# Last-in-step q product on TensorE, later scans, and a 128x512 product moved from VectorE to GpSimd in a graph layer

### What does this kernel compute?

```python
m    = concat([x[dst], x[src], edge_attr @ W_e + b_e]) @ W_pre + b_pre
s1   = segment_sum(m, dst);  s2 = segment_sum(m * m, dst)
mean = s1 / degc[:, None]
std  = sqrt(relu(s2 / degc[:, None] - mean * mean) + EPS)
mx, mn = segment_max(m, dst), segment_min(m, dst)       # 0 where a node has no edge
aggr = concat([mean, std, mx, mn])
out  = concat([x, aggr, aggr * amplification, aggr * attenuation]) @ W_post + b_post
x    = layernorm(x + out @ W_lin + b_lin)
```

### Which lines change?

Three things. TensorE's `pQ` product moves to the end of the step, behind `pY`. ScalarE writes `SQ` at the head of the next step, and both scans come one step later (LAG_SCAN = 2); the variance follows one step later at the end of VectorE's step, while `pT` keeps its lag of 5. The product `MU = SS * 1/degree` leaves VectorE: GpSimd does it at the head of its step and then gathers three groups ahead; before, GpSimd's loop held gathers only. The output store moves behind the first part of ScalarE's step, and masks are loaded one step ahead instead of two.

```diff
-LAG_Q, LAG_MEAN, LAG_VAR, LAG_STD, LAG_TT, LAG_STORE = 1, 2, 3, 4, 5, 6
+LAG_Q, LAG_SCAN, LAG_MEAN, LAG_VAR, LAG_STD, LAG_TT, LAG_STORE = 1, 2, 3, 3, 4, 5, 6
...
+AHEAD_MASK = 1
+AHEAD_GATHER = 3
@@ gpsimd
-                gather(Turn(0, SLOTS - 1))
-                with pool.Fori(1, NG // SLOTS) as r:
...
+                def step(i):
...
+                    t = i.back(LAG_MEAN)
+                    if t.within(NG):
+                        after(pool, sums_done, t)
+                        after(pool, t_done, t.back(SLOTS))
+                        nc.gpsimd.tensor_tensor(MU[t.slot][:, :], SS[t.slot][:, :], EM[t.slot][:, :, 0], ALU.mult).then_inc(mean_done, 1)
+                    t = i.back(-AHEAD_GATHER)
+                    if t.within(NG):
+                        gather(t)
+                run(pool, FULL0, FULL1, TOTAL, step)
@@ vector
-                    t = i.back(LAG_MEAN)
-                    if t.within(NG):
-                        after(dve, sums_done, t)
-                        after(dve, t_done, t.back(SLOTS))
-                        V.tensor_tensor(MU[t.slot][:, :], SS[t.slot][:, :], EM[t.slot][:, :, 0], ALU.mult).then_inc(mean_done, 1)
...
-                    t = i.back(LAG_Q)
+                    t = i.back(LAG_SCAN)
                     before = t.back(1)
...
+                        after(dve, mean_done, t.back(SLOTS))
...
+                    v = i.back(LAG_VAR)
+                    if v.within(NG):
+                        after(dve, mean_done, v)
+                        after(dve, m2_done, v)
+                        V.tensor_tensor(VV[v.slot][F:P, :], MU[v.slot][F:P, :], VV[v.slot][F:P, :], ALU.subtract).then_inc(var_done, 1)
@@ tensor: the block of LAG_Q moves from behind L903 to behind L932
+                        mm(pQ[:, :], QW[:, :], XT[t.slot][:, :], start=True, stop=True).then_inc(q_done, 1)
@@ scalar: the block of SQ moves from behind the XN copies to the head of the step
+                    t = i.back(LAG_SCAN)
+                    if t.within(NG):
+                        after(act, sums_done, t.back(SLOTS))
+                        after(act, q_done, t)
+                        own_wait()
+                        A(SQ[t.slot][0:F, :], pQ[0:F, :], ACT.Copy)
+                        A(SQ[t.slot][F:P, :], pQ[F:P, :], ACT.Square).then_inc(sq_done, 1)
```

More of the change, by code:

```diff
@@ L138, in build @@
     TOTAL = NG + LAG_OUT
-    FULL0, FULL1 = 20, (NG - 2 - AHEAD) // SLOTS * SLOTS
+    FULL0, FULL1 = 20, (NG - 2 - AHEAD_GATHER) // SLOTS * SLOTS
     ctx = ExitStack()
@@ L402, in _ @@
                 load_masks(Turn(0, 0))
-                load_masks(Turn(0, 1))
                 def tables(i):
@@ L444, in step @@
                             load_indices(t)
-                    t = i.back(-AHEAD)
+                    t = i.back(-AHEAD_MASK)
                     if t.within(NG):
@@ L520, in _ @@
                                         pattern=[[0, G]], channel_multiplier=-1).then_inc(s_ident, 1)
-                for g in range(1, SLOTS - 1):
+                for g in range(1, AHEAD_GATHER):
                     gather(Turn(0, g))
@@ L527, in _ @@
                 last.then_inc(digits_made, 1)
-                gather(Turn(0, SLOTS - 1))
-                with pool.Fori(1, NG // SLOTS) as r:
[L530 to L534, removed]
+                def step(i):
+                    if i.value is None and i.number == LAG_MEAN:
+                        pool.wait_ge(digits_made, 2)
+                        pool.wait_ge(s_ident, 9)
+                    t = i.back(LAG_MEAN)
[7 more added lines that the diff above has]
+                run(pool, FULL0, FULL1, TOTAL, step)
             @block.vector
@@ L774, in step @@
                                         ALU.mult).then_inc(z_done, 1)
[L775 to L778, removed]
                     if c.within(NG):
@@ L904, in step @@
                         last.then_inc(xn_turned, 1)
[L905 to L910, removed]
                     t = i
@@ L934, in step @@
                         last.then_inc(y_done, 1)
+                    t = i.back(LAG_Q)
+                    if t.within(NG):
+                        after(pe, xt_copied, t)
+                        after(pe, attr_in, t.back(t.slot % 2), 16)
+                        after(pe, maxes_done, t.back(1))
+                        mm(pQ[:, :], QW[:, :], XT[t.slot][:, :], start=True, stop=True).then_inc(q_done, 1)
                     if i.value is None:
@@ L999, in step @@
                         A(R[t.slot][:, :, SC:ROW], esc_t[:, bass.ds(t.number, 1), :, :].rearrange("p o k c -> p (o k) c"), ACT.Copy).then_inc(packed, 1)
+                    t = i.back(LAG_OUT)
+                    if t.within(NG) and t.slot % 2 == 0:
+                        n = t.number
+                        at = t.number * (G * F) if isinstance(t.number, int) else act.snap(t.number * (G * F))
+                        after(act, o_done, t.back(-1))
+                        from_ = OS[:, t.slot:t.slot + 2, :, :].rearrange("p s k f -> p (s k) f")
+                        if not isinstance(n, int) or n < NG - 2:
+                            act.dma_start(dram(out, at, [[F, P], [P * F, 2 * K], [1, F]]), from_).then_inc(o_stored[t.slot], 32)
+                        else:
+                            act.dma_start(dram(out, n * G * F, [[F, P], [P * F, K + LAST_TILES], [1, F]]),
+                                         from_[:, 0:K + LAST_TILES, :]).then_inc(o_stored[t.slot], 16)
+                            act.dma_start(dram(out, (n * G + (K + LAST_TILES) * P) * F, [[F, LAST_ROWS], [1, F]]),
+                                         from_[0:LAST_ROWS, K + LAST_TILES, :]).then_inc(o_stored[t.slot], 16)
                     t = i.back(LAG_Y)
@@ L1006, in step @@
                         A(XNT[t.slot][:, 1, :, :].rearrange("p a b -> p (a b)"), pN[:, 1, :], ACT.Copy).then_inc(xn_copied, 1)
[L1007 to L1013, removed]
                     t = i
```

### What did one profiled run look like?

How to read it: one execution, slowest core, us unless ns; L and a number is a source line. 1 busy time by engine, 2 the same in 40 slices (tenths; PEclk the granted TensorE clock), 3 DMA queues, 4 the chain that set the end, 5 groups by cost and what they waited for, 6 DMA issues and landing times. The chain is left out here.

```text
span 886.1 us, 31793 instructions
## 1 busy us (share of the span) xinstructions
PE 720.7 (81%) x9961; PEld 557.0 (63%) x9962; DVE 784.6 (89%) x1346; ACT 686.3 (77%) x1669; POOL 487.1 (55%) x472
## 2 busy tenths in 40 slices
PE   1457888888888888898889888888888889888874
PEld 1244566666666666666666666666666666666763
DVE  8878989999999999999999999999999999999753
ACT  0026668888888888888888888888888888888665
POOL 7966676657457457546645745744754755640000
PEclk9878999999999999999999999999999999999998
DMA  2234697988978878888788887898888888876352
GB/s 60 92 87 132 146 192 164 205 180 178 180 178 180 176 171 194 177 163 195 172 169 183 177 180 166 187 180 177 177 181 169 187 177 171 192 173 110 75 112 54
DMA packets 290132, 142.27 MB, mean 161 GB/s; under 512 B 267807, under 2 KB 267935, under 8 KB 290083
## 3 DMA queue, kind: packets, MB, share of 16 engines
q1 hardware_dynamic: 222820, 103.15, 54.4%
q0 software_dynamic: 16464, 25.72, 13.9%
q10 hardware_dynamic: 50800, 12.80, 6.2%
HBM read 114.67 MB, written 26.89 MB: 160 GB/s over the span
## 5 line engine op out<-in xcount | busy, mean ns | idle before, releaser
L498 POOL DMA_INDIRECT XA<-in_x,idx x392 | 436.7, 1114 | 303.2 <-DMA idx<-in_src 182.4
L890 PE MATMUL pT<-RM,MM 128*64 128x192 f32 x1568 | 200.4, 333 | 10.9 <-DVE Z L781 10.9
L890 PE MATMUL pT<-RF,MU 128*64 128x192 f32 x1568 | 199.1, 331 | 0.0
L932 PE MATMUL pY<-WN,shared 128*64 128x64 f32 x3136 | 113.0, 225 | 80.0 <-ACT shared L1006 80.0
L798 DVE TENSOR_TENSOR_SCAN MM<-EM,MM,pQ 128x512 f32<-128x512 bf16 x98 | 125.4, 1279 | 51.0 <-ACT SQ L1013 33.7
L932 PEld LDWEIGHTS pY<-WN,shared 128*64 128x64 f32 x3136 | 99.4, 138 | 93.7 <-ACT shared L1006 93.7
L890 PEld LDWEIGHTS pT<-RF,MU 128*64 128x64 f32 x1568 | 117.1, 140 | 14.0
L903 PE MATMUL pN<-ident,shared_x 128*128 128x128 f32 x784 | 107.0, 280 | 22.0 <-DVE shared_x L809 19.8
L803 DVE TENSOR_TENSOR_SCAN SS<-EM,SS,SQ 128x512 f32<-128x512 bf16 x98 | 123.3, 1258 | 0.0
L890 PEld LDWEIGHTS pT<-RM,MM 128*64 128x64 f32 x1568 | 108.3, 139 | 23.9 <-issue 12.0
L903 PEld LDWEIGHTS pN<-ident,shared_x 128*128 128x128 f32 x784 | 83.9, 141 | 42.1 <-DVE shared_x L809 35.2
(11 more groups left out here) (212 smaller groups left out, 1012.9 us busy)
## 6 DMA issues: line engine op xcount, KB each, us to landing
EM<-mask_scratch SPq DMA_DIRECT2D x98, 512.0 KB, 4.8
win_all<-row_scratch SPq DMA_DIRECT2D x784, 29.8 KB
row_scratch<-R SPq DMA_DIRECT2D x98, 136.0 KB, 6.0
XT<-in_edge_attr POOLq DMA_DIRECT2D x49, 256.0 KB, 5.8
shared_x<-in_x SPq DMA_DIRECT2D x48, 256.0 KB
out<-shared ACTq DMA_DIRECT2D x48, 256.0 KB
XA<-in_x,idx POOLq DMA_INDIRECT x392
idx<-in_src SPq DMA_DIRECT2D x25, 8.0 KB, 2.0
```

The source lines that it names most:

```text
L498: pool.indirect_dma_start(out=XA[t.slot][:, k, :], out_offset=None, in_=x[:, :], in_offset=bass.IndirectOffsetOnAxis(ap=idx[:, t.slot, k:k ...
L890: mm(T[at:at + HALF, k, 0:3 * F], of[t.slot][:, k * P + at:k * P + at + HALF], w[:, :, :].rearrange("p a b -> p (a b)"), start=(k % (K // ...
L932: last = mm(pY[at:at + HALF, q * F:(q + 1) * F], XNT[n.slot][:, u, q, at:at + HALF], w[:, :], start=(q == 0 and u == 0), stop=(q == K - 1 ...
```

### How long did it take before?

| what | value |
|---|---|
| median of the runs | 887.78 us |
| profiled execution, its own time / its span | 888.14 us / 886.1 us |
| busy: DVE, PE, ACT, POOL | 784.6 (89%), 720.7 (81%), 686.3 (77%), 487.1 us (55%) |
| granted TensorE clock, mean | 0.977 of full speed |
| DVE busy from 300 to 700 us | 369.45 of 400.00 us |
| POOL busy from 300 to 700 us | 237.04 of 400.00 us |

### What was predicted before the run?

VectorE set the 8.06 us step; afterwards three chains near 7.5 us (TensorE, the max scan loop, GpSimd) would give about 7.75 us, 0.3 us less over some 85 steps, 26 us: 862 us, range 840 to 890 us.

### Faster or slower?

Change in run time: +9.1%.

The changed kernel takes 967.21 us (median, 964.03 to 971.96) against 887.33 us before: a ratio of 1.0905, 95% interval 1.0843 to 1.0967. It is 9% slower, where 862 us had been forecast.

A forecast was written before the change was run, and what follows sets the result against it.

The forecast's parts named there:

- VectorE would be relieved of the 0.6 to 0.68 us product and of the 0.47 us wait for SQ: VectorE, steady step: without the MU product and the wait ahead of the max scan, it alone could step in about 7.0 us.
- TensorE would stay at 7.2 to 7.5 us: TensorE, each step: 7.2 us of work, plus some 0.3 us of pY's wait for the XN copies, so 7.5 us.
- the loop of max scan, pQ, pT and Z: New loop through TensorE and VectorE: max scan frees pQ, then pT, then VectorE's Z to next max scan; 7.4 us plus semaphores.
- The ramps stay as they are: Ramps outside some 85 steady steps: no change there, the 26 us gain coming from the steady steps.
- GpSimd would need 1.2 us or a little more for the product and 7.2 to 7.8 us a step: GpSimd, each step: gathers and half an attribute load about 5.5 us, plus product and index wait, 7.2 to 7.8 us.
- Three chains near 7.5 us: TensorE, the new loop and GpSimd, waiting on each other: about 7.75 us a steady step, 0.3 us less.
- The strongest way to the other side: GpSimd's product late behind gathers and index wait, slowing or slowed by VectorE: 8.3 us a step, about 905 us; slower, chance 0.18.

### Why was the prediction wrong?

The prediction took 887 us down to 862 us, from a steady step of 8.06 us to 7.75 us. The kernel came out at 967 us, with a steady step of 8.75 us.

**The main cause: the GpSimd product, which costs 97 us on top of an order that alone gains 16 us.** With the new order and the product left on VectorE the kernel took 870.4 us, against 886.5 us for the kernel before, measured beside it. With the product on GpSimd it took 967.2 us. The 97 us have two halves, taken out one after the other.

**First half, 49 us: the product stood in GpSimd's queue behind a wait that had been slack.** Once in four steps GpSimd waits for its gather indices, which SyncE loads only when all four gathers before have landed, and behind eight window loads (5.08 us at 509.39 us). Before, the queue held only gathers that ran ahead, and 182.4 us of that wait were slack. (With the product on VectorE the new order took 870.4 us with the index waits and 873.0 us without them, so they cost nothing where only gathers stand behind them.) In the changed kernel the wait holds back a product that ScalarE's square reads within about a step. In one of the worst cases the square waited 3.29 us, TensorE 3.81 us, its clock fell to 0.51, and pQ took 2.08 instead of 1.12 us. With the indices loaded one group at a time and earlier, and nothing else changed, the kernel took 918.5 us, and 20 waits of that square, 45.2 us together, were gone.

**Second half, 48 us: the product took back from VectorE more than it had relieved it of.** The variance, one-hot and row sum, each with two inputs in SBUF, were held up while GpSimd read SBUF. In the changed kernel these and the sum scan grew by 68.6 us in all; the product had been 66.9 us. With the indices and the attribute load both out of the way the variance took 1.63 us instead of 0.69 in the mean, and the kernel 916.1 us. VectorE then loses 0.94 us a step for the 0.68 us taken off, and the step is 8.20 us long where it is 7.74 us with the product on VectorE; the rest of that difference goes with waits for the late variance, on ScalarE (60.8 instead of 9.1 us over the whole span) and behind it on TensorE. A GpSimd product whose result nobody reads, with the true one back on VectorE, gave 925.0 us; number patterns in its place, which read nothing, gave 873.0 us. The Trainium skill states this rule in "SBUF — State Buffer", section "Who interferes with whom": a VectorE instruction with two SBUF inputs contends with a GpSimd instruction that reads SBUF, and not with one that only writes it. These two runs agree: with the product that reads the kernel takes 52.0 us more than with the patterns that only write, and with the patterns 2.6 us more than with neither, 0.3 per cent.

**Point by point.**

- *VectorE would be relieved of the 0.6 to 0.68 us product and of the 0.47 us wait for SQ.* The second came true: the max scan has no idle time before it. The first did not: this is the step that failed in the sum. The product was counted as gone from VectorE, when it was only executed elsewhere at VectorE's cost, and it returned as 0.7 to 1 us of longer operations a step in the mean. (VectorE's idle time was also read too small: it was 30.5 us in the 400 us, and 23.4 us is only the part ahead of the max scan.)
- *TensorE would stay at 7.2 to 7.5 us, and the loop of max scan, pQ, pT and Z at 7.4 us.* At full clock this was borne out: with the product left on VectorE a steady step was 7.63 to 7.93 us. What was missed is the loop in the ramp, when the rest of the pipeline is empty. TensorE idles 2.0 to 2.7 us ahead of pQ, the granted clock is 0.66 in the mean, pQ takes 2.04 us and the pT products nearly 5, and the loop takes 10.23 us. That is in the changed kernel from about 57 to 150 us, and for a shorter time with the order alone. The 16th max scan came 31.7 us later than before in the changed kernel, and 16.4 us later with the order alone, which gained 28 us from there to its last one. "The ramps stay as they are" was wrong.
- *GpSimd would need 1.2 us or a little more for the product and 7.2 to 7.8 us a step.* The product takes 1.3 us when nothing is in its way, so the length was nearly right. The index wait was put into this sum as an average, a fourth of it per step. This term failed too, in its form and not in its size: 54.1 us of such waits over 98 steps is 0.55 us a step, about what had been added. But it comes whole, in one step of four, ahead of a product that has only part of a step of slack, and that step lasts 9.1 to 13.6 us.
- *Three chains near 7.5 us would settle at 7.75 us.* The mean distance between max scans was 8.86 us (52.0 to 911.2 us, 97 steps) instead of 7.98 before. The 7.74 us of the new order without the product is no support for the 7.75 us: there VectorE still does the product and is busy for 387.6 of 400 us, so that the agreement is luck.
- *The strongest way to the other side* named this: the product late behind gathers and index wait, and slowed by or slowing VectorE, 905 us. The mechanism was right, its chance of 0.18 and its size were too small: both halves happened at once, and the falling clock was not in it.

What stays open: by how much the two halves depend on each other (they were taken out in one sequence, not in both), and the division of the 36 us that the product alone cost in the old order. It was not tried to start the product beside VectorE operations that read PSUM, such as the max scan, which one product in the trace left at its 1.25 us.

### What carries over to other kernels?

Before an elementwise product is moved from VectorE to GpSimd, list the VectorE operations with two SBUF inputs that will run beside it: here they grew by 0.7 to 1 us a product in the mean, and the product had relieved VectorE of 0.68 us. Then look at what already waits in the queue it joins: a wait that was slack for prefetches becomes a stall for a result that another engine reads within a step, and it counts whole, not as an average. And where a reordering makes a serial loop through TensorE, price that loop once at full clock and once at half.

### What did the runs show of the hardware?

- GpSimd and VectorE take turns, in both directions. A GpSimd product that began during VectorE's node scaling took 1.84 instead of 1.3 us, and the 0.69 us variance behind it 1.67 us, ending 0.54 us after the product. Having begun first did not save the other side: in the old order a one-hot that began 0.60 us before the product took 2.46 instead of 0.745 us, and the product its usual 1.30 us.
- A VectorE operation with one input in PSUM was not held up: the max scan of 514.39 us, beside a GpSimd product, took 1.25 us, and none of the changed kernel's 98 max scans took more than 1.28 us. The sum scan behind it, with both inputs in SBUF, took 1.62 instead of 1.26 us.
- The same 128 x 512 product takes 1.31 us on GpSimd and 0.68 us on VectorE, a factor of 1.9. The Trainium skill, "GPSIMD Engine Reference", section 3.1, gives 1.96 for an addition of 2,048 elements; the traces agree for a product of 512.
- TensorE's idling shows up twice: in five steps of 10.23 us it idled 2.0 to 2.7 us each, and its mean granted clock was 0.66, with pQ at 2.04 instead of 1.12 us.
- A wait's label can name a bystander: ScalarE's wait for the late product was put down to "issue".
